# GpSimd's zero fill of the value pads and its scaling of two weight matrices change places in its queue

## The chip, the cores and the metric

One core of one Trainium2 chip. The metric is the device time of one execution of the whole program in microseconds (us); the median of several executions counts. The engines are TensorE (PE in the profile; PEld is its weight load), VectorE (DVE), ScalarE (ACT), GpSimd (POOL) and SyncE (SP), which issues the transfers. Each engine runs its own queue of instructions in order; they meet at semaphores.

## The reference, cut to what matters

Tokens x of shape 2 x 256 x 256 (two batches) pass three blocks, each added to x behind a layer normalisation. First, four layers of self attention, cross attention and a gated MLP with 1024 hidden values. Second, an attention over the 16 tokens before each token, with sigmoid weights. Third, a feed-forward block whose weights are rounded to three values and whose tokens are rounded to 8 bits.

```
# block 1, end of its last layer l = 3 (per batch)
x = x + silu(h3 @ Wg.T) * (h3 @ Wu.T) @ Wd.T
xattn = rmsnorm(x, nf)                      # X0 += x * rstd * nf
# block 2: window attention of layernorm(X0)
tau = sigmoid(q . k_window / 4);  msg = sum_w tau * v_window
y = x + msg @ wo.T;  out = layernorm(y) * gamma + beta
# block 3, weights (gate, up, down)
scale = 1 / max(mean(abs(w)), 1e-5);  wq = clip(round(w * scale), -1, 1) / scale
```

## The kernel before, in words

Tokens lie on the 128 partitions; each batch has two tiles of 128 tokens (QT = 2), and every weight matrix lies in SBUF with its 256 input rows as two blocks (KT = 2). The order of work on each engine is written out by hand in `rest` of that engine, and the order of a queue is the order of the calls there. The stretch around the change is the MLP of the last layer (NL - 1 = 3) and what follows it.

The gate and up products of that MLP run in 16 units, numbered n = 8 b + f: batch b, block f of 128 hidden values. Of each unit, `split_high(l, n)` on ScalarE (line 1377) rounds the weights to a short format into `WFH`, `split_low(l, n)` on VectorE (line 2008) subtracts that from the weights in `WC` and gives the rest in `WFL`, `gate_up(l, b, f)` on TensorE (line 688) makes 12 products out of them, `gate` on ScalarE applies silu into `SG`, and `hidden(l, b, f)` on VectorE (line 2024) multiplies by the up half, which lies in PSUM, and gives `HID`. `gate_up` waits for `wl_set`, the semaphore of `split_low`. The tokens are split in the same way: `tokens_high(l, b)` and `tokens_low(l, b)` (line 2019, `HL`), the latter of which raises `hx_set`; with batch 1 of the last layer it stands at NL * B. `down` on TensorE (line 701) multiplies by Wd, and `residual` on VectorE (line 1945) adds the result in PSUM to `X`. `squares` and `mean_square` (ScalarE line 1297, VectorE line 1827, `ms`) and GpSimd's `rsqrt` (line 2605, `rstd`) give the scale of the last rmsnorm, and `add_layers` (line 2070) adds the result to `X0`.

VectorE's queue in batch 1's MLP reads: tokens_high(3, 1), split_low 10, tokens_low(3, 1), residual(3, 0, "y0"), split_low 11, mean_square(NL, 0, 0), hidden(1, 0), split_low 12, hidden(1, 1), split_low 13, hidden(1, 2), hidden(1, 3), split_low 14, add_layers(0), layernorm_stats, split_low 15, hidden(1, 4), hidden(1, 5), layernorm_apply, hidden(1, 6), hidden(1, 7), window_T(0) (line 2076, the copy of batch 0's transposed tokens from PSUM into `hT`), residual(3, 1, "y1").

GpSimd has five kinds of work there. `scale_ternary(w)` (line 2679) scales one of the three weight matrices of block 3, 128 x 2048, in place in `WF`; ScalarE's `ternary` makes three values out of each later (line 1460). `value_pads` (line 2672) fills with zeros the buffers in which block 2 spreads its values over strips of 32 columns, two fills of 128 x 1536 in `AQ`; VectorE's `window_middle_v` and ScalarE's `window_v` wait for its semaphore `vz_set`. `weigh_last(b)` (line 2659, `ON<-X,bias`) multiplies the tokens by the weights of the last rmsnorm, behind `residual` of that batch. `rsqrt` and `ln_rsqrt` are powers of two columns. `add_beta(b)` (line 2665) adds beta to `X0` behind `an_set[b]`, that is behind layernorm_apply.

Of the kernel before, what the change touches and what calls it, by code (L numbers as in the profile page):

```python
# [15 lines left out]
B, L, D = 2, 256, 256  # L16
H, HD = 16, 16
NL = 4
# [71 lines left out]
def perceiver(nc, x_in, ctx_in, seg_in, wa_in, wb_in, wc_in, nrm_in, bias_in, vec_in, wt_in, wf_in, const_in, out):  # L90
    stack = ExitStack()
    with stack:
# [6 lines left out]
        def sem(name):  # L99
            return stack.enter_context(nc.semaphore(name))  # L100
# [121 lines left out]
        wh_set, wl_set, hh_set, hx_set = (sem(n) for n in ("wh_set", "wl_set", "hh_set", "hx_set"))  # L222
# [51 lines left out]
        def full(l, use):  # L274
            return d_full[uses[l, use] % DBANKS]
# [4 lines left out]
        def filled(l, use):  # L280
            return full(l, use), uses[l, use] // DBANKS + 1
# [5 lines left out]
        def emptied(l, use):  # L287
            return free(l, use), uses[l, use] // DBANKS + 2
# [2306 lines left out]
        def _(pool):  # L2595
# [7 lines left out]
            def rsqrt(l, i, b):  # L2603
                pool.wait_ge(ms_set[b], l * NORMS + i + 1)
                nc.gpsimd.tensor_tensor(rstd[:, i * B + b, :], ms[:, i * B + b, :], mhalf[:, :], ALU.pow)\  # L2605
                    .then_inc(rstd_set[b], 1)

            def ln_rsqrt(n):
                pool.wait_ge(ln_var[n % B], n // B + 1)
                nc.gpsimd.tensor_tensor(lrs[:, n, :], lve[:, n, :], mhalf[:, :], ALU.pow).then_inc(ln_rstd[n % B], 1)  # L2610
# [13 lines left out]
            def sines(l, b, t):  # L2624
                half = HD // 2
                pool.wait_ge(*emptied(l, f"qk{b}{t}"))
                q = QK[b][:, t, :].rearrange("p (m d) -> p m d", d=HD)
                r = RT[b][:, t, :].rearrange("p (m d) -> p m d", d=HD)

                m = H if l == b == 0 else 2 * H  # L2630
                for to, of in ((0, half), (half, 0)):
                    g = nc.gpsimd.tensor_tensor(r[:, 0:m, to:to + half], q[:, 0:m, of:of + half],
                                                sin[:, t, to:to + half].unsqueeze(1).broadcast_to([P, m, half]), ALU.mult)
                g.then_inc(sin_set[b], 1)

            def add_bo(l, b):
                if l == 0:
                    pool.wait_ge(x_kept[b], 1)
                else:
                    pool.wait_ge(*filled(l, f"n0{b}"))  # L2640
                    pool.wait_ge(ss_set[b], l * NORMS)
                pool.wait_ge(bias_ld, l * 16 + 16)
                x = X[:, 2 * b:2 * b + 2, :]
                nc.gpsimd.tensor_tensor(x, x, bias[:, 3 * D:4 * D].unsqueeze(1).broadcast_to([P, QT, D]), ALU.add)\
                    .then_inc(xbo_set[b], 1)

            def causal(l, r):

                pool.wait_ge(t_exp, l * ROUNDS + r + 1)
                t = min(r % 3, 1)  # L2650
                T = PTR[:, r % 2, :].rearrange("p (h k n) -> p h k n", k=t + 1, n=P)[:, :, t, :]
                nc.gpsimd.affine_select(T, T, [[0, 16 // (t + 1)], [1, P]], ALU.is_ge, 0.0, base=0, channel_multiplier=-1)\  # L2652
                    .then_inc(causal_set, 1)

            def weigh_last(b):

                pool.wait_ge(vec_ld, 16)
                pool.wait_ge(*emptied(NL - 1, f"y{b}"))
                nc.gpsimd.tensor_tensor(On[b][:, :, :], X[:, 2 * b:2 * b + 2, :], vec[:, 0:D].unsqueeze(1).broadcast_to([P, QT, D]),
                                        ALU.mult).then_inc(xn_set[b], 1)  # L2660

            def add_beta(b):
                pool.wait_ge(an_set[b], 1)
                x = X0[:, 2 * b:2 * b + 2, :]
                nc.gpsimd.tensor_tensor(x, x, vec[:, 2 * D:3 * D].unsqueeze(1).broadcast_to([P, QT, D]), ALU.add)\
                    .then_inc(beta_set[b], 1)

            def value_pads():

                pool.wait_ge(*filled(NL - 1, "cwo1"))  # L2670
                for b in range(B):
                    g = pool.memset(VPF[b], 0.0)
                g.then_inc(vz_set, 1)

            def scale_ternary(w):
                if w == 0:
                    pool.wait_ge(wf_ld, 16)
                    pool.wait_ge(mw_set, 1)
                nc.gpsimd.tensor_scalar(WF[:, w, :], WF[:, w, :], rw[:, w:w + 1], MAGIC, ALU.mult, ALU.add).then_inc(tern_step, 1)
# [30 lines left out]
            def layer(l, further):  # L2710
                causal(l, 5)
                rsqrt(l, 1, 1)
                if further:
                    all_blocks(l, 0)
                rsqrt(l, 2, 0)
                if further:
                    all_blocks(l, 1)
                rsqrt(l, 2, 1)
                rsqrt(l + 1, 0, 0)
                sines(l + 1, 0, 0)  # L2720
                sines(l + 1, 0, 1)
                rsqrt(l + 1, 0, 1)
                causal(l + 1, 0)
                sines(l + 1, 1, 0)
                sines(l + 1, 1, 1)
                causal(l + 1, 1)
                add_bo(l + 1, 0)
                causal(l + 1, 2)
                causal(l + 1, 3)
                rsqrt(l + 1, 1, 0)  # L2730
                add_bo(l + 1, 1)
                causal(l + 1, 4)
# [20 lines left out]
            def rest(further):  # L2753
                pool.wait_ge(seg_set, 1)
                causal(0, 4)
                causal(0, 5)
                add_bo(0, 1)
                rsqrt(0, 1, 1)
                if further:
                    all_blocks(0, 0)  # L2760
                rsqrt(0, 2, 0)
                if further:
                    all_blocks(0, 1)
                rsqrt(0, 2, 1)
                rsqrt(1, 0, 0)
                add_bo(1, 0)
                sines(1, 0, 0)
                sines(1, 0, 1)
                causal(1, 0)
                rsqrt(1, 0, 1)  # L2770
                add_bo(1, 1)
                sines(1, 1, 0)
                sines(1, 1, 1)
                causal(1, 1)
                causal(1, 2)
                causal(1, 3)
                rsqrt(1, 1, 0)
                causal(1, 4)
                for l in range(1, NL - 1):
                    layer(l, further)  # L2780


                causal(NL - 1, 5)
                rsqrt(NL - 1, 1, 1)
                if further:
                    all_blocks(NL - 1, 0)
                rsqrt(NL - 1, 2, 0)
                if further:
                    all_blocks(NL - 1, 1)
                scale_ternary(0)  # L2790
                rsqrt(NL - 1, 2, 1)
                weigh_last(0)
                scale_ternary(1)
                value_pads()
                rsqrt(NL, 0, 0)
                scale_ternary(2)
                ln_rsqrt(2)
                add_beta(0)
                weigh_last(1)
                rsqrt(NL, 0, 1)  # L2800
                ln_rsqrt(3)
                add_beta(1)
                ln_rsqrt(4)
                ln_rsqrt(6)
                ln_rsqrt(5)
                ln_rsqrt(7)


            with pool.If(nb < 1):
                rest(False)  # L2810
            with pool.Else():
                rest(True)
# [68 lines left out]
```

## Time and profile before

| | |
|---|---|
| time, median of 3 runs | 582.13 us |
| the three runs | 580.86, 582.13, 587.64 us |
| profiled execution: span from the first to the last instruction | 584.77 us |
| mean granted clock of TensorE, share of full speed | 0.982 |

The profiled execution has no time recorded beside its span; it is a further execution than the three timed ones, and its span lies 2.64 us above their median. The clock has two levels: 1.00 in the profile is 2.4 GHz and 0.50 is 1.2 GHz. All times on the engines below are counted from the start of the span. In a row of the timeline the first number is the start in us, the second the duration in us (of all instructions of the row together where it says x2 or more), and the bracket says how long the engine sat idle before it and what released it. Starts and durations of neighbouring instructions on an engine overlap a little, since the next is taken in before the last has left.

### The profile page before, as it was taken

To read this page: it belongs to the slowest core of one execution; us is meant where nothing else is said; L and a number is where in the kernel's file an instruction comes from. 1 tells how busy PE (TensorE), PEld (TensorE's weight loads), DVE (VectorE), ACT (ScalarE), POOL (GpSimd) and SP (SyncE) were. 2 spreads that over 40 slices of the span, in tenths; PEclk is the share of its full clock that TensorE was granted. 3 is DMA by queue.
4 is the path that set the end of the run, shared out by engine and by line. 5 is a ranking of instruction groups with operands and counts; after the bars stand their busy time and mean duration, and the time that the engine had idled before them with its cause. 6 is when DMAs were issued, how large, how long until landed. Compare 5 with 4: busy or idle time off the path is not lost.

```text
span 584.8 us, 15276 instructions
## 1 busy us (share of the span) xinstructions
PE 528.3 (90%) x6585; PEld 409.0 (70%) x6586; DVE 356.2 (61%) x669; ACT 282.2 (48%) x509; POOL 116.2 (20%) x125
## 2 busy tenths in 40 slices
PE   4988898999998988999998989999989989899765
PEld 2666665988676656988766649987766669887514
DVE  5977356566564655665745474573755546752796
ACT  1165654623346456433445636243574666326542
POOL 5241200022332100021622000021621001621100
PEclk9999999999999999999999989999999989999977
DMA  8300080010500100200501200203101100000001
GB/s 324 151 2 2 3 322 4 14 61 1 217 38 3 39 36 3 73 0 2 216 2 39 75 1 1 73 1 142 76 7 31 67 2 1 1 0 2 2 2 40
DMA packets 4682, 30.38 MB, mean 52 GB/s; under 512 B 1153, under 2 KB 1665, under 8 KB 2818
## 3 DMA queue, kind: packets, MB, share of 16 engines
q1 hardware_dynamic: 4610, 29.35, 13.5%
q8 instruction: 54, 0.88, 0.6%
q14 instruction: 18, 0.15, 0.1%
HBM read 28.82 MB, written 0.52 MB: 50 GB/s over the span
## 4 chain that ended last, share of the span: by engine, by line
PE 73%; DVE 13%; ACT 9%; issue 2%; POOL 1%; DVEq 0%; ACTq 0%; POOLq 0%
PE psD L345 15%; PE QD L688 13%; PE psD L701 10%; PE QD L442 7%; DVE AQ L1904 5%; PE QD L482 5%; ACT PTR L1331 4%; PE psD L339 3%; PE psD L502 3%; PE psD L688 2%; PE psD L523 2%; PE psD L509 2%; PE QD L475 2%; PE psD L383 2%; DVE MX L1901 2%
## 5 line engine op out<-in xcount | busy, mean ns | idle before, releaser
L1331 ACT ACTIVATE PTR<-QD 128x2048 f32<-128x2048 f32 x40 | 74.9, 1873 | 56.4 <-PE QD L482 47.5
L1904 DVE TENSOR_REDUCE AQ<-QD 128x8 f32<-128x2048 f32 (+1 forms) x24 | 55.0, 2291 | 27.7 <-PE QD L442 27.5
L688 PE MATMUL QD<-HH,WFH 128*128 128x256 f32 x224 | 69.1, 309 | 1.7 <-DVE WFL L2008 1.7
L2605 POOL TENSOR_TENSOR rstd<-ms,mhalf 128x2 f32<-128x2 f32 x26 | 19.2, 737 | 250.0 <-DVE ms L1827 246.8
L688 PE MATMUL QD<-HL,WFH 128*128 128x256 f32 x224 | 63.3, 283 | 0.0
L688 PE MATMUL QD<-HH,WFL 128*128 128x256 f32 x224 | 63.3, 283 | 0.0
L1901 DVE TENSOR_REDUCE MX<-QD 128x16 f32<-128x2048 f32 x16 | 36.7, 2293 | 39.6 <-PE QD L442 39.6
L2008 DVE TENSOR_TENSOR WFL<-WC,WFH 128x512 fp32r<-128x512 f32 x64 | 46.5, 757 | 20.0 <-ACT WFH L1377 19.4
L701 PE MATMUL psD<-WC,HID 128*128 128x256 f32 x256 | 58.5, 382 | 0.0
L345 PE MATMUL psD<-WAB,hT 128*128 128x256 f32 (+1 forms) x152 | 53.2, 488 | 0.9 <-DVE hT L1842 0.9
L701 PEld LDWEIGHTS psD<-WC,HID 128*128 128x128 f32 x256 | 47.6, 190 | 7.2 <-issue 1.0
L2652 POOL TENSOR_SCALAR_AFFINE_SELECT PTR<-PTR 128x1024 f32<-128x1024 f32 (+1 forms) x24 | 34.5, 1438 | 88.3 <-ACT PTR L1331 88.3
L1377 ACT ACTIVATE WFH<-WC 128x512 fp32r<-128x512 f32 x64 | 40.2, 629 | 24.4 <-PE QD L688 23.8
L442 PE MATMUL QD<-AQ 32*128 32x128 f32 (+1 forms) x1024 | 46.5, 312 | 0.0
L688 PEld LDWEIGHTS QD<-HH,WFH 128*128 128x128 f32 x224 | 42.8, 191 | 4.9 <-DVE WFL L2008 2.4
L688 PEld LDWEIGHTS QD<-HH,WFL 128*128 128x128 f32 x224 | 42.8, 191 | 1.7 <-issue 1.4
L688 PEld LDWEIGHTS QD<-HL,WFH 128*128 128x128 f32 x224 | 42.8, 191 | 0.0
L442 PEld LDWEIGHTS QD<-AQ 32*128 32x128 f32 x1024 | 35.2, 186 | 7.7 <-issue 5.5
L1297 ACT ACTIVATE hs<-X 128x256 f32<-128x256 f32 x48 | 19.5, 409 | 42.6 <-DVE X L1945 42.6
L1339 ACT ACTIVATE QO<-psD 128x512 f32<-128x512 f32 (+1 forms) x40 | 20.5, 513 | 36.7 <-PE psD L502 19.0
L345 PEld LDWEIGHTS psD<-WAB,hT 128*128 128x128 f32 x152 | 27.9, 196 | 14.7 <-issue 10.8
L345 PE MATMUL psD<-WAB,oT 128*128 128x256 f32 x144 | 35.4, 389 | 3.0 <-ACT oT L1343 3.0
(186 smaller groups left out, 992.2 us busy)
## 6 DMA issues: line engine op xcount, KB each, us to landing
WC<-in_wc SPq DMA_DIRECT2D x4, 3072.0 KB, 10.2
WAB<-in_wa SPq DMA_DIRECT2D x4, 1024.0 KB, 6.4
WAB<-in_wb SPq DMA_DIRECT2D x4, 1024.0 KB, 4.8
WF<-in_wf SPq DMA_DIRECT2D x1, 3072.0 KB, 11.3
bias<-in_bias SPq DMA_DIRECT2D x4, 512.0 KB, 5.7
WAB<-in_wt SPq DMA_DIRECT2D x1, 1024.0 KB, 7.4
X<-in_x SPq DMA_DIRECT2D x2, 256.0 KB, 2.7
out_x<-X SPq DMA_DIRECT2D x4, 128.0 KB, 2.4
```

The lines of the kernel that those rows point to most:

```text
L345: mm = pe.matmul(bank(l, use)[:, col:col + n], lhs(k), rhs(k), start=(k == 0), stop=(k == KT - 1))
L442: mm = pe.matmul(quad[a][:, at:at + keys], QKT[b][rows(a), s, q * P:(q + 1) * P], QKT[b][rows(a), s, L:L + keys], start=False, stop=True, ...
L482: mm = pe.matmul(quad[a][:, at:at + P], QKT[b][rows(a), s, L + k * P:L + (k + 1) * P], Q2[rows(a), n * P:(n + 1) * P], start=(at == 0), st ...
L688: mm = pe.matmul(S[:, w * L:(w + 1) * L], wp[:, m, :], hp[:, k, :], start=(k == 0 and j == 0), stop=(k == KT - 1 and j == 2))
L701: mm = pe.matmul(bank(l, use)[:, t * D:(t + 1) * D], AT[b][:, f, t * P:(t + 1) * P], Wd[:, f, :], start=(f == 0 and t == 0), stop=(f == FT ...
L1331: nc.scalar.activation(PTR[:, r % 2, :], QD[:, :], ACT.Exp, scale=SCALE if r < SELF_ROUNDS else 1.0).then_inc(t_exp, 1)
L1339: nc.scalar.activation(OA[:, 0:n], bank(l, use)[:, 0:n], ACT.Copy).then_inc(free(l, use), 1)
L1377: nc.scalar.activation(w_high(n), WCt[:, :, f * P:(f + 1) * P], ACT.Copy).then_inc(wh_set, 1)
L1901: v = dve.tensor_reduce(MX[:, :, ss[0] // 2, :].rearrange("p t (r c) -> p r c t", r=SG_H)[:, :, at:at + 2, :], QD[:, :].rearrange("p (r s ...
L1904: v = dve.tensor_reduce(QKR[b][:, t, 0, h, MAXROW].rearrange("p (s r) -> p r s", r=SG_H), QD[:, :].rearrange("p (r s n) -> p r s n", r=4, ...
L2008: dve.tensor_tensor(w_low(n), WCt[:, :, f * P:(f + 1) * P], w_high(n), ALU.subtract).then_inc(wl_set, 1)
L2652: nc.gpsimd.affine_select(T, T, [[0, 16 // (t + 1)], [1, P]], ALU.is_ge, 0.0, base=0, channel_multiplier=-1)\
```

## The change

In GpSimd's queue `value_pads` moves ahead of `weigh_last(0)` and gets one more wait: for `hx_set` at NL * B, which is the end of `tokens_low(NL - 1, 1)`, batch 1's last rounded tokens. `scale_ternary(1)` moves from behind `weigh_last(0)`, and `scale_ternary(2)` from behind `rsqrt(NL, 0, 0)`, to behind `add_beta(0)`. No instruction is added to an engine but that wait, and none is taken away.

```
@@ def value_pads():
                 pool.wait_ge(*filled(NL - 1, "cwo1"))
+                pool.wait_ge(hx_set, NL * B)
                 for b in range(B):
                     g = pool.memset(VPF[b], 0.0)
                 g.then_inc(vz_set, 1)
@@ def rest(further):   # of GpSimd
                 scale_ternary(0)
                 rsqrt(NL - 1, 2, 1)
+                value_pads()
                 weigh_last(0)
-                scale_ternary(1)
-                value_pads()
                 rsqrt(NL, 0, 0)
-                scale_ternary(2)
                 ln_rsqrt(2)
                 add_beta(0)
+                scale_ternary(1)
+                scale_ternary(2)
                 weigh_last(1)
                 rsqrt(NL, 0, 1)
```

## Rows read from the trace of the kernel before

**Rows 1.** The page: busy time of each engine (share of the span) and instructions.
```profile
PE 528.3 (90%) x6585; PEld 409.0 (70%) x6586; DVE 356.2 (61%) x669; ACT 282.2 (48%) x509; POOL 116.2 (20%) x125
```

**Rows 2.** The chain of waits that ended last, 504 to 522 us: start, us, what.
```profile
504.04 4.39 DVE ms L1827
...
508.60 3.10 PE QD L688 x24
...
518.46 3.46 PE psD L701 x16
```

**Rows 3.** Timeline of PE around the change and at the end.
```profile
500.77 0.47 PE L688 MATMUL QD<-HH,WFH 128*128 128x256 f32 x1
...
506.58 0.28 PE L688 MATMUL QD<-HL,WFH 128*128 128x256 f32 x1
508.60 0.36 PE L688 MATMUL QD<-HH,WFH 128*128 128x256 f32 x1 [1.75 <-DVE WFL L2008]
...
578.99 2.16 PE L819 MATMUL psD<-WC,HID 128*128 128x256 bf16 x16
```

**Rows 4.** Timeline of POOL, 490 to 532 us.
```profile
492.35 1.98 POOL L2679 TENSOR_SCALAR WF<-WF,rw 128x2048 f32<-128x2048 f32 x1 [20.52 <-DVE rw L2165]
...
501.99 1.31 POOL L2659 TENSOR_TENSOR ON<-X,bias 128x512 f32<-128x512 f32 x1 [5.87 <-DVE X L1945]
503.27 2.50 POOL L2679 TENSOR_SCALAR WF<-WF,rw 128x2048 f32<-128x2048 f32 x1
505.70 2.71 POOL L2672 MEMSET AQ<- 128x1536 f32 x2
508.52 0.70 POOL L2605 TENSOR_TENSOR rstd<-ms,mhalf 128x2 f32<-128x2 f32 x1
509.20 1.99 POOL L2679 TENSOR_SCALAR WF<-WF,rw 128x2048 f32<-128x2048 f32 x1
...
515.79 1.30 POOL L2665 TENSOR_TENSOR X<-X,bias 128x512 f32<-128x512 f32 x1 [0.85 <-DVE hs L2041]
522.79 1.30 POOL L2659 TENSOR_TENSOR ON<-X,bias 128x512 f32<-128x512 f32 x1 [5.70 <-DVE X L1945]
```

**Rows 5.** Timeline of DVE, 488 to 548 us.
```profile
492.38 0.69 DVE L1945 TENSOR_TENSOR X<-X,psD 128x512 f32<-128x512 f32 x1 [0.22 <-PE psD L345]
...
499.83 0.68 DVE L2019 TENSOR_TENSOR HL<-hT,HH 128x512 fp32r<-128x512 f32 x1
501.15 0.69 DVE L1945 TENSOR_TENSOR X<-X,psD 128x512 f32<-128x512 f32 x1 [0.64 <-PE psD L701]
503.25 0.75 DVE L2008 TENSOR_TENSOR WFL<-WC,WFH 128x512 fp32r<-128x512 f32 x1 [1.40 <-ACT WFH L1377]
504.04 4.39 DVE L1827 TENSOR_SCALAR ms<-ss 128x2 f32<-128x2 f32 x1
505.70 2.73 DVE L2024 TENSOR_TENSOR HID<-SG,QD 128x256 f32<-128x256 f32 x1
...
506.96 1.47 DVE L2008 TENSOR_TENSOR WFL<-WC,WFH 128x512 fp32r<-128x512 f32 x1
...
509.76 1.97 DVE L2008 TENSOR_TENSOR WFL<-WC,WFH 128x512 fp32r<-128x512 f32 x1
...
517.04 0.42 DVE L2024 TENSOR_TENSOR HID<-SG,QD 128x256 f32<-128x256 f32 x1 [1.33 <-ACT SG L1385]
...
518.82 0.68 DVE L2076 COPY hT<-psD 128x512 f32<-128x512 f32 x1
...
523.62 0.49 DVE L1827 TENSOR_SCALAR ms<-ss 128x2 f32<-128x2 f32 x1 [0.97 <-ACT hs L1297]
```

**Rows 6.** Timeline of ACT, 480 to 590 us.
```profile
534.81 2.01 ACT L1460 ACTIVATE WAB<-WF,negmagic 128x2048 bf16<-128x2048 f32 x1
```

**Rows 7.** Busy time by stretch; after the engines, PEclk is the granted clock.
```profile
555.00:562.00 7.00, 5.71 (x18) 1.84 (x16) 6.69 (x22) 2.75 (x4) 0.69 (x1) 0.54 0.01 2
...
572.00:580.00 8.00, 6.87 (x48) 5.17 (x48) 6.39 (x13) 1.28 (x2) 0.00 (x0) 0.57 0.07 20
```

More of the change, by code:

```diff
@@ L2670, in value_pads @@
                 pool.wait_ge(*filled(NL - 1, "cwo1"))
+                pool.wait_ge(hx_set, NL * B)
                 for b in range(B):
@@ L2791, in rest @@
                 rsqrt(NL - 1, 2, 1)
+                value_pads()
                 weigh_last(0)
-                scale_ternary(1)
-                value_pads()
                 rsqrt(NL, 0, 0)
-                scale_ternary(2)
                 ln_rsqrt(2)
                 add_beta(0)
+                scale_ternary(1)
+                scale_ternary(2)
                 weigh_last(1)
```

## The prediction

> **What bounds the kernel now.** I read the page first: TensorE is busy for 90% of the span and GpSimd for 20% [rows 1], so a change of GpSimd's queue can only count where GpSimd holds something up. Next I read the chain of waits around the change. It runs on TensorE from 501 us, leaves it, goes through one VectorE instruction on two columns, `mean_square(NL, 0, 0)`, that is recorded with 4.39 us, and comes back to TensorE at 508.60 [rows 2]. The timeline of TensorE shows what this costs. Units 8 to 11 are 48 products from 500.77 on, the last of which starts at 506.58, one every 0.12 us behind the first; unit 12 could start at 506.70. It starts at 508.60, released by `split_low` [rows 3]. That is 1.90 us. The 24 products of units 12 and 13 then take 3.10 us in the chain [rows 2] against 24 x 0.12 = 2.88 us, so that restarting costs up to 0.2 us more; from the last product's start the refill itself is 0.08 us (the first is recorded with 0.36 us, its successors with 0.28), and I take that. The stall is worth 1.98 us.
>
> Then why did VectorE take so long? The timeline of GpSimd beside that of VectorE answers. GpSimd works without a gap from 501.99 to 508.41: `weigh_last(0)`, `scale_ternary(1)`, the two fills of `value_pads` [rows 4]. `mean_square` starts at 504.04, inside the scaling, and is released at 508.43, 0.02 us after the fills end [rows 5]. The four instructions behind it start at 505.70 to 506.96, that is once the scaling (to 505.77) is over and at their ordinary spacing (0.33 + 0.60 + 0.33 us), and all end at 508.43 too [rows 5]. So I read two holds: the scaling keeps `mean_square` from starting its work, and the fills keep it from leaving, with everything behind it in the queue. The `split_low` of units 12 and 13 are among these, hence TensorE's wait. Two other rows have the same look: `split_low` 14 starts at 509.76 under `scale_ternary(2)` (to 511.19) and takes 1.97 us, and a `mean_square` at 523.62 takes 0.49 us and ends at 524.11, with `weigh_last(1)` ending at 524.09 [rows 4, 5].
>
> **The change, part by part.** No work is added, so the sum is made of positions.
>
> *The fills.* They now wait for `tokens_low(3, 1)`, which ends at 499.83 + 0.68 = 500.51 [rows 5]. GpSimd takes some 0.1 us to go (0.09 from 508.43 to 508.52 at `rsqrt` [rows 4, 5]), so they run from 500.6 to 500.6 + 2.71 = 503.3. Queued behind the new wait on GpSimd are `weigh_last(0)` and `rsqrt(NL, 0, 0)`. The first goes from 501.99 to 503.3 at the earliest. VectorE asks for both only in `add_layers(0)`, which stands four `hidden` and three `split_low` further on, behind the one of 509.76 [rows 5], so that 1.3 us are covered; without this cover they would be paid in full. In the window of the fills VectorE has one instruction, the residual at 501.15, one of whose inputs lies in PSUM, and from 503.25 `split_low` 11. The same residual at 492.38 ran its ordinary 0.69 us under a scaling [rows 4, 5]. No row shows it under a fill: bounds are 0 and its release at the end of the fill (rivals). I take 0, by that nearest row.
>
> *What holds mean_square afterwards.* `split_low` 11 starts at 503.25 as before, since ScalarE gives its input then; in the trace it is hardly longer (0.75 us) beside a GpSimd instruction that starts 0.02 us later and pays 0.5 us itself (2.50 against 1.98) [rows 4, 5]. I expect the same of `weigh_last(0)`: 503.3 + 1.3 + 0.5 = 505.1. `mean_square` at 504.04 is held until then, 0.7 us earlier than the end of its present first hold, and with no fill behind it it leaves at once. Then `hidden(1, 0)` at 505.1, `split_low` 12 from 505.4 to 506.1. `rsqrt(NL, 0, 0)` follows on GpSimd at 505.2 for 0.7 us [rows 4]; if it goes ahead of `split_low` 12 that one ends at 505.9 + 0.6 = 506.5. TensorE wants it at 506.70 and starts 0.17 us behind its release (508.60 - 508.43 [rows 3, 5]), so at 506.3 to 506.7. `split_low` 13 follows within 1.0 us (0.33 + 0.60 + the start), at 507.5, and is wanted at 506.70 + 1.44 = 508.1. So nothing new is late, by a margin that may be none at unit 12, and all of 1.98 us is gained there. Bounds of this step: 1.98 and, if `split_low` 11 goes second, 1.7 (rivals).
>
> *scale_ternary(2) leaves 509.20.* It held `split_low` 14 by 1.97 - 0.68 = 1.3 us, but TensorE had units 12 and 13 until 511.7 and `down` behind it. Nothing is gained or lost.
>
> *Both scalings behind add_beta(0).* `add_beta(0)` starts at 515.79 now [rows 4], so 1.98 us earlier at 513.8; it ends at 515.1. If layernorm's chain also moves up by what VectorE no longer loses at `split_low` 14, it can be a further 1.3 us earlier. The scalings run from 515.1 to 519.1 at 1.98 us each [rows 4], to 520.1 with 0.5 us of contention each. Queued behind them is `weigh_last(1)`, which waits for the residual of batch 1 and starts at 522.79 now [rows 4], 520.8 after the shift: cover of 0.7 to 1.7 us, without which the rest of the scaling would be paid. The takers of the scaled weights are ScalarE's `ternary`; the first runs at 534.81 [rows 6], more than 12 us later, also after the shift. On VectorE the instructions in that window are `hidden(1, 6)` (517.04 now), `hidden(1, 7)` and the copy of `window_T(0)` (518.82) [rows 5], all with an input in PSUM. The row of 492.38 says that they aren't held; the bound on the other side is a rival. `value_pads` stands out of the way of everything that waits for `vz_set`, which it already did.
>
> *Where the gain goes.* From 508.60 to 521.92, the end of `down`, the chain stays on TensorE [rows 2], so all of that and what it releases comes earlier by 1.98 us. The sum: 0 + 1.98 + 0 + 0 = 1.98 us, of which I take 1.9, as the restart is counted with 0.08 us. Against the span: 584.77 - 1.9 = 582.9. Against the median, which lies 2.64 us below that span, I assume that the timed runs have the same stall, since nothing in it depends on the clock: 582.13 - 1.9 = 580.2.
>
> One rule of the notes speaks on the holds. The Trainium skill, page "GPSIMD Engine Reference", section "Key points", says that GpSimd shares its SBUF interfaces with VectorE and contends with VectorE instructions that have two SBUF inputs or run in a two-port mode. By it the residual, `hidden` and the copy are free, as the row of 492.38 has it, and it lowers the chance of the two rivals on them. But by it `split_low` 11, with two SBUF inputs, contends with a fill too, where the rows let `split_low` 13 start on time under one; the time by that rule is the second rival's, 580.4.
>
> **Rivals.** *Fills hold the residual.* If any VectorE instruction is kept from running until 503.3, the residual ends at 504.0 instead of 501.84; `weigh_last(0)` runs from 504.1 to 505.9 with contention, `mean_square` leaves then, `hidden(1, 0)` and `split_low` 12 end at 506.9, and at 507.3 if `rsqrt` goes between. TensorE loses 0.7 us of the 1.98: gain 1.3, time 580.8. For it: `mean_square` was kept to the end of the fills. Against: the row of 492.38, and the on-time starts at 505.70 to 506.96 under the fills.
>
> *weigh_last goes before split_low 11.* The fills end at 503.3, a tie with 503.25. If GpSimd keeps its turn, as it did from 503.27 to 508.41, `weigh_last(0)` ends at 504.7 and `split_low` 11 at 505.3. TensorE wants it at 505.26 (unit 11, twelve products ahead of 506.70) and starts 0.17 us behind its release: 0.2 late, plus 0.08 for the restart. Gain 1.7, time 580.4.
>
> *The scalings hold hidden and the copy.* If PSUM readers are held after all, `hidden(1, 6)` waits until the scalings end, and is through with 0.33 us and the release 0.5 us later, between 518.3 (add_beta at its earliest) and 520.6. `down` of the last four units ends at 521.9 now [rows 2], 519.9 after, and wants unit 6 half of 3.46 us before, at 518.2. TensorE loses 0.1 to 2.4 us; with the late ends the change comes to nothing: 582.1. Against it stands the row of 492.38.
>
> *The clock: slower.* TensorE falls to 1.2 GHz in some stretches: most of 555 to 562 us (0.54) and of 572 to 580 (0.57) [rows 7]. The first is 7 x 0.46 / 0.5 = 6.4 us at half speed. A fall like it that comes while TensorE is the bound (508 to 522 us) costs 3.2 us: net 1.3 slower, 583.4. It decides from 4 us of TensorE-bound work at 1.2 GHz, since half of that eats the gain. What the granted clock does with a schedule 2 us earlier no row tells. In the tail the same question has a smaller price: TensorE's last products (578.99, sixteen in 2.16 us [rows 3]) begin about the end of the slow stretch. If the last 4 us of that stretch, which I take as TensorE's on the chain, ran at full speed, they would take 2 us less; if those last products ran at half speed throughout, up to 1.5 us more.
>
> **How the numbers follow.** Forecast, 1.8 to 2.0 us gained: 0.55 (580.1 to 580.3). weigh_last first: 0.14 (580.4). Residual held: 0.10 (580.8). Scalings hold VectorE: 0.05 (582.1). Clock in the TensorE-bound stretch: 0.07 (583.4, slower). Clock in the tail otherwise placed: 0.09 (578.2 to 581.7). The range takes in all but the clock in the TensorE-bound stretch, and its lower end, the tail's, also covers that the runs before lie as much as 1.3 us below their own median: 578.2 to 582.5. A change of 2% is 11.6 us, about what a measurement of this kernel can tell from no change; no case comes near it on either side: faster 0.01, same 0.98, slower 0.01.
>
> **What would show it.** Right: the fills at 500.6 to 503.3 with an ordinary 0.69 us residual under them; `weigh_last(0)` right behind them with some 1.8 us; a `mean_square` of about 1 us ending with it; TensorE without the wait for `split_low` at unit 12; the scalings behind `add_beta(0)` with ordinary `hidden` and copy beside them. Wrong: a new TensorE wait at unit 11 or 12, a residual or copy of over 1 us, `weigh_last(1)` held by the second scaling, or the slow stretches of the clock elsewhere.

## The result, and the profile after

The changed kernel runs in 582.47 us, the median of 20 runs (580.19 to 584.98). The kernel before, also run 20 times, has a median of 584.63 us (580.86 to 588.25), 2.5 us above the median of its first three runs. The ratio of the two is 0.9959, 95% interval 0.9939 to 0.9978: a gain of 2.4 us, 1.3 to 3.6 us. The interval leaves out 1.00, so the gain is clear of the scatter; it is far below 2%.

The page of the profile after, where [rows 1] stood before:

```profile
PE 521.8 (90%) x6585; PEld 405.7 (70%) x6586; DVE 353.7 (61%) x669; ACT 282.3 (49%) x509; POOL 116.0 (20%) x125
```

The span is 578.8 us against 584.77, which is 6.0 us less. Only a third of that is the effect of the change. The chain of waits after, in the form of [rows 2], lets one split it:

```profile
498.19 8.62 PE QD L688 x72
506.81 3.45 PE psD L701 x16
...
513.57 3.46 PE psD L701 x16
```

Units 8 to 13 are one piece of 72 products now, 8.62 us from the start of unit 8 to `down`. Before, the chain has them in pieces:

```profile
501.12 1.44 PE QD L688 x12
...
511.70 3.45 PE psD L701 x16
```

That is 511.70 - 501.12 = 10.58 us, 1.96 us more. The other 4 us aren't of the change. 501.12 - 498.19 = 2.93 us were there before the stretch begins, and some 1.06 us come behind it (the last VectorE instruction starts at 575.30 instead of 581.25, 5.95 us earlier in all). Busy time by stretch, last but two the granted clock, first of the kernel before and then of the one after, gives the reason:

```profile
340.00:355.00 15.00, 12.99 (x157) 8.20 (x150) 8.73 (x15) 6.26 (x9) 0.69 (x1) 0.89 0.01 1
468.00:483.00 15.00, 13.46 (x141) 9.89 (x140) 7.00 (x15) 10.64 (x21) 0.69 (x1) 0.89 0.01 2
```

```profile
340.00:355.00 15.00, 13.00 (x175) 9.28 (x168) 9.08 (x17) 7.38 (x11) 0.69 (x1) 1.00 0.00 1
465.00:480.00 15.00, 12.99 (x146) 10.12 (x145) 8.66 (x15) 10.36 (x20) 0.69 (x1) 1.00 0.01 2
...
557.00:567.00 10.00, 5.81 (x23) 2.09 (x21) 9.52 (x20) 5.60 (x7) 0.00 (x0) 0.83 0.00 0
567.00:575.00 8.00, 5.93 (x63) 4.47 (x60) 7.64 (x15) 2.34 (x3) 0.00 (x0) 1.00 0.06 20
```

The execution before had TensorE at 1.2 GHz for part of two stretches in layers where both kernels are the same, and for most of 555 to 562 and of 572 to 580 us [rows 7]; the one after had none of these, and one partial fall at 557 to 567. One execution of each is no measure of a 2 us change; the stretch from unit 8 to `down`, at full clock in both, is.

The timeline of GpSimd after, for [rows 4] (its lines stand one further down in the changed kernel, 2673 for 2672 and 2680 for 2679):

```profile
497.70 2.70 POOL L2673 MEMSET AQ<- 128x1536 f32 x2 [4.52 <-DVE HL L2019]
500.36 1.81 POOL L2659 TENSOR_TENSOR ON<-X,bias 128x512 f32<-128x512 f32 x1
502.28 0.70 POOL L2605 TENSOR_TENSOR rstd<-ms,mhalf 128x2 f32<-128x2 f32 x1
...
509.87 1.28 POOL L2665 TENSOR_TENSOR X<-X,bias 128x512 f32<-128x512 f32 x1 [1.44 <-DVE hs L2041]
511.12 3.92 POOL L2680 TENSOR_SCALAR WF<-WF,rw 128x2048 f32<-128x2048 f32 x2
517.89 1.30 POOL L2659 TENSOR_TENSOR ON<-X,bias 128x512 f32<-128x512 f32 x1 [2.84 <-DVE X L1945]
```

And that of VectorE, for [rows 5]:

```profile
498.22 0.69 DVE L1945 TENSOR_TENSOR X<-X,psD 128x512 f32<-128x512 f32 x1 [0.64 <-PE psD L701]
500.31 0.69 DVE L2008 TENSOR_TENSOR WFL<-WC,WFH 128x512 fp32r<-128x512 f32 x1 [1.40 <-ACT WFH L1377]
501.11 1.09 DVE L1827 TENSOR_SCALAR ms<-ss 128x2 f32<-128x2 f32 x1
502.11 0.41 DVE L2024 TENSOR_TENSOR HID<-SG,QD 128x256 f32<-128x256 f32 x1
502.44 0.68 DVE L2008 TENSOR_TENSOR WFL<-WC,WFH 128x512 fp32r<-128x512 f32 x1
...
512.14 0.42 DVE L2024 TENSOR_TENSOR HID<-SG,QD 128x256 f32<-128x256 f32 x1 [2.35 <-ACT SG L1385]
...
513.92 0.68 DVE L2076 COPY hT<-psD 128x512 f32<-128x512 f32 x1
```

What to see: `mean_square` (line 1827) takes 1.09 us instead of 4.39, and is gone at 502.20, just behind `weigh_last(0)` (502.17). The fills (497.70 to 500.40) lie over a residual that takes its ordinary 0.69 us. The two scalings (511.12 to 515.04) lie over a `hidden` and over the copy from PSUM, both of ordinary length. `weigh_last(1)` waits 2.84 us for its residual behind the scalings, so that they are covered.

### The profile page after: what moved, and what is told of

Same layout as the page of the kernel before. It is cut to its first block, busy times and chain, and to the rows that moved or that the text cites. A ratio compares the mean times of both kernels' runs of the same rounds, so it can differ in the third digit from the quotient of the medians.

```text
span 578.8 us, 15277 instructions
## 1 busy us (share of the span) xinstructions
PE 521.8 (90%) x6585; PEld 405.7 (70%) x6586; DVE 353.7 (61%) x669; ACT 282.3 (49%) x509; POOL 116.0 (20%) x125
## 4 chain that ended last, share of the span: by engine, by line
PE 75%; DVE 12%; ACT 9%; issue 2%; POOL 1%; DVEq 0%; ACTq 0%; POOLq 0%
PE psD L345 16%; PE QD L688 14%; PE psD L701 10%; PE QD L442 7%; DVE AQ L1904 5%; PE QD L482 5%; ACT PTR L1331 4%; PE psD L339 3%; PE psD L502 3%; PE psD L688 2%; PE psD L523 2%; PE psD L509 2%; PE psD L383 2%; PE QD L475 2%; DVE MX L1901 2%
## 5 line engine op out<-in xcount | busy, mean ns | idle before, releaser
L2008 DVE TENSOR_TENSOR WFL<-WC,WFH 128x512 fp32r<-128x512 f32 x64 | 44.1, 696 | 19.4 <-ACT WFH L1377 18.6
```

The source lines that it names most:

```text
L2008: dve.tensor_tensor(w_low(n), WCt[:, :, f * P:(f + 1) * P], w_high(n), ALU.subtract).then_inc(wl_set, 1)
```

## The experiments

All were run beside the kernel before; ratios are to that, with the 95% interval. Most of these intervals are wider than the effects and take in 1.00, so that the gains below are mostly read from the traces, one profiled execution each. Since single executions differ by the clock elsewhere, the trace gives a second measure for each: from the start of unit 8 to the start of `down` in the chain, 10.58 us before and 8.62 us at best. I call the excess over 8.62 the loss; before it is 1.96 us. TensorE's granted clock was 1.00 over this stretch in every trace whose loss is given.

**Each half of the change alone.** The fills moved, the scalings left:

```
 rsqrt(NL - 1, 2, 1)
+value_pads()              # with the new wait
 weigh_last(0)
 scale_ternary(1)
-value_pads()
 rsqrt(NL, 0, 0)
```

> Only the fills move (with their wait); the scalings keep their places behind weigh_last(0) and behind rsqrt(NL, 0, 0). Theory of two holds (a scaling keeps mean_square from starting its work, a fill keeps it from leaving): GpSimd's train is now fills, weigh_last(0), second scaling, and ends some 7 us after the fills' start. mean_square stands 3.5 us behind the fills' start and is held by weigh_last(0) and, if GpSimd keeps its turn, by the scaling, 3 us; no fill follows, so it leaves then. The split_low of unit 12 ends about 1 us later, 1.3 to 1.6 us too late for TensorE: of 1.98 us about 0.5 is gained. If VectorE gets its turn between weigh_last(0) and the scaling: mean_square 1.1 us as after the whole change, but split_low 12 meets the scaling and is held by it; also a TensorE wait, 1 to 1.5 us. Rival (the fills alone are the cost, wherever the scalings stand): no TensorE wait, full gain of 1.9 us.

Ratio 0.9996 (0.9974 to 1.0018). The timeline of VectorE in this run:

```profile
500.81 1.09 DVE L1827 TENSOR_SCALAR ms<-ss 128x2 f32<-128x2 f32 x1
501.81 0.41 DVE L2024 TENSOR_TENSOR HID<-SG,QD 128x256 f32<-128x256 f32 x1
502.14 2.22 DVE L2008 TENSOR_TENSOR WFL<-WC,WFH 128x512 fp32r<-128x512 f32 x1
```

and of GpSimd and TensorE:

```profile
501.85 1.97 POOL L2680 TENSOR_SCALAR WF<-WF,rw 128x2048 f32<-128x2048 f32 x1
```

```profile
504.42 0.39 PE L688 MATMUL QD<-HH,WFH 128*128 128x256 f32 x1 [0.79 <-DVE WFL L2008]
```

`mean_square` got through between `weigh_last(0)` and the scaling, and `split_low` 12, with two inputs in SBUF, was held by the scaling until 503.82 and took 0.54 us more. The chain's stretch is 9.67 us, the loss 1.05 us, so this half gains 0.9 by the trace: the second of the two courses named, with a recorded wait of 0.79 us where I had 1 to 1.5. The rival (fills alone) fell.

The scalings moved, the fills left behind `weigh_last(0)` and without the wait:

```
 weigh_last(0)
-scale_ternary(1)
 value_pads()
 rsqrt(NL, 0, 0)
-scale_ternary(2)
 ln_rsqrt(2)
 add_beta(0)
+scale_ternary(1)
+scale_ternary(2)
```

> Only the scalings move behind add_beta(0); the fills stay behind weigh_last(0), without the new wait. Theory of two holds: the fills lie from the end of weigh_last(0), 0.75 us ahead of mean_square, to 1.96 us behind its start. mean_square is recorded with some 2 us; hidden(1, 0) starts on time, within 0.3 us of it, since a fill lets work go on, and all leave with the fills' end, 0.5 us ahead of TensorE's need. No TensorE wait at unit 12: the whole 1.9 us is gained by this half alone. Rival of one hold (nothing runs on VectorE until the fills end): hidden(1, 0) starts only with the fills' end, split_low 12 ends 1.0 us behind that, TensorE waits some 0.6 us, gain 1.3 us.

Ratio 0.9971 (0.9943 to 0.9999), loss 0. In this run the fills lie from 503.77 to 506.48. VectorE's timeline:

```profile
504.59 1.93 DVE L1827 TENSOR_SCALAR ms<-ss 128x2 f32<-128x2 f32 x1
504.86 1.66 DVE L2024 TENSOR_TENSOR HID<-SG,QD 128x256 f32<-128x256 f32 x1
505.65 0.86 DVE L2008 TENSOR_TENSOR WFL<-WC,WFH 128x512 fp32r<-128x512 f32 x1
506.26 0.42 DVE L2024 TENSOR_TENSOR HID<-SG,QD 128x256 f32<-128x256 f32 x1
```

`mean_square` starts at its time and leaves with the fills' end; `hidden` starts 0.27 us after it and not at 506.5, and `split_low` 12, started at 505.65, leaves at 506.51, 0.03 us after the fills end, so that its work was done under them. That is what tells two holds from one. This half alone takes all 1.96 us off the path (the 72 products are one piece of 8.62 us again).

**The same train in another order.** The kernel before, `value_pads()` ahead of `scale_ternary(1)`:

```
 weigh_last(0)
+value_pads()
 scale_ternary(1)
-value_pads()
 rsqrt(NL, 0, 0)
```

> Before with one exchange: the fills stand ahead of the second scaling, not behind it; the train of GpSimd is as long as before (5.2 us behind weigh_last(0)). Theory of two holds: mean_square leaves when the fills end, 2 us behind its start, with hidden(1, 0) and split_low 12 worked off meanwhile; split_low 13 meets the scaling and is held to its end, 1 us late or less: TensorE waits 0 at unit 12 and 0.5 to 0.7 us at unit 13, gain 1.3 us. Rival of one hold by the whole train: mean_square recorded with some 4.4 us as before, TensorE waits 1.8 us at unit 12, no gain.

Ratio 0.9977 (0.9948 to 1.0006). `mean_square` is recorded with 1.93 us; `split_low` 13, held by the scaling, with 2.33 us, and TensorE waits at unit 13:

```profile
502.15 2.33 DVE L2008 TENSOR_TENSOR WFL<-WC,WFH 128x512 fp32r<-128x512 f32 x1
```

```profile
504.54 0.39 PE L688 MATMUL QD<-HH,WFH 128*128 128x256 f32 x1 [0.22 <-DVE WFL L2008]
```

The chain's stretch is 9.09 us, the loss 0.47 us, the gain 1.5 us. GpSimd is busy for as long as before (116.2 us in both), so the length of its train isn't the cost; its order is.

**GpSimd untouched.** On VectorE `mean_square(NL, 0, 0)` moves behind `split_low` 13:

```
 split_low(NL - 1, 11)
-mean_square(NL, 0, 0)
 hidden(NL - 1, 1, 0)
 split_low(NL - 1, 12)
 hidden(NL - 1, 1, 1)
 split_low(NL - 1, 13)
+mean_square(NL, 0, 0)
```

> GpSimd as before; on VectorE mean_square(NL, 0, 0) moves from ahead of hidden(1, 0) to behind split_low 13. Theory of two holds, with the fill's hold on mean_square alone and not on instructions with one write: split_low 12 waits for the end of the scaling (0.6 us), runs under the fills and leaves with an ordinary duration, so does split_low 13; mean_square is held at the end for about 1 us, where no one needs it. No TensorE wait, full gain of 1.9 us with GpSimd's queue untouched. Rival (a fill keeps any VectorE instruction from leaving): split_low 12 is recorded until the end of the fills and TensorE waits 1.7 us as before, no gain.

Ratio 0.9967 (0.9942 to 0.9992), loss 0. The fills lie at 503.80 to 506.52 as in the kernel before; VectorE beside them:

```profile
503.20 1.22 DVE L2008 TENSOR_TENSOR WFL<-WC,WFH 128x512 fp32r<-128x512 f32 x1 [0.37 <-ACT WFH L1377]
504.34 0.41 DVE L2024 TENSOR_TENSOR HID<-SG,QD 128x256 f32<-128x256 f32 x1
504.67 0.68 DVE L2008 TENSOR_TENSOR WFL<-WC,WFH 128x512 fp32r<-128x512 f32 x1
505.27 1.28 DVE L1827 TENSOR_SCALAR ms<-ss 128x2 f32<-128x2 f32 x1
```

A `split_low` runs and leaves under a fill in its ordinary 0.68 us; only `mean_square` is kept, now at no one's cost. So the fill holds one kind of instruction, and the others were held by standing behind it.

**The change without its wait.**

```
 pool.wait_ge(*filled(NL - 1, "cwo1"))
-pool.wait_ge(hx_set, NL * B)
```

> The whole change without its new wait for hx_set. The fills then run 3.7 us earlier, right behind rsqrt(3, 2, 1). Theory of two holds: normalise(3, 2, 1), which multiplies SBUF tokens by a column in two-port form and starts at that rsqrt's end, can't leave before the fills end, 2.7 us later; TensorE's transposes of batch 1 (line 339) wait for it, 1.9 us, and everything behind them is as late. The gain at unit 12 (1.9 us) is paid back there: the time of before within 0.4 us. Rival (the wait isn't needed for speed, since a fill holds only what the scaling had already stopped): no such TensorE wait, the gain of the whole change stays.

Ratio 1.0025 (0.9993 to 1.0056). The loss behind unit 8 is 0, but ahead of it the fills (494.90 to 497.60) meet `normalise`, two instructions:

```profile
494.99 3.00 DVE L1833 TENSOR_SCALAR hs<-X,rstd 128x256 f32<-128x256 f32 x2 [0.49 <-POOL rstd L2605]
```

```profile
498.05 0.66 PE L339 MATMUL psD<-const,hs 128*128 128x128 f32 x4 [1.98 <-DVE hs L1833]
```

They take 3.00 us instead of 0.62, and TensorE waits 1.98 us. So the fills can't move ahead of `weigh_last(0)` without the wait: it puts the fills where VectorE has no instruction that they hold.

**Doubtful prices.** The kernel before with wider fills (2048 columns each):

```
-g = pool.memset(VPF[b], 0.0)
+g = pool.memset(AQ[b][:, 0:2048], 0.0)
```

> Before, with each fill over 2048 columns instead of 1536 (the 512 more are unused there and never read). By the fill's 1.36 us per 1536 columns the two take 0.9 us longer. Theory of two holds: mean_square is recorded with 5.3 instead of 4.4 us and TensorE's wait at unit 12 grows from 1.75 to 2.65 us; 0.9 us slower than before. Rival (the wait is set by something that only ends at the same time): it stays 1.75 us.

Ratio 1.0003 (0.9966 to 1.004), which can't tell 0.9 us. The trace can (a row each of GpSimd, VectorE and TensorE):

```profile
506.25 3.57 POOL L2672 MEMSET AQ<- 128x2048 f32 x2
504.57 5.28 DVE L1827 TENSOR_SCALAR ms<-ss 128x2 f32<-128x2 f32 x1
510.01 0.36 PE L688 MATMUL QD<-HH,WFH 128*128 128x256 f32 x1 [2.63 <-DVE WFL L2008]
```

The chain's stretch is 11.48 us and the loss 2.86 us, 0.90 more than before. The stall follows the end of the fills.

And with the fills cut down to 2 columns, which leaves the value pads unfilled and the result unusable:

```
-g = pool.memset(VPF[b], 0.0)
+g = pool.memset(VPF[b][:, 0:2], 0.0)
```

> Before, with the fills cut to 2 columns each, so that the value pads aren't zero. Splits the 1.98 us between the two holds. Theory of two holds: mean_square leaves with the end of the scaling, 1.7 us behind its start; hidden(1, 0) and split_low 12 need 1.0 us more, and TensorE waits 0.1 to 0.3 us at unit 12: gain 1.6 to 1.8 us. So the scaling's hold alone would cost nearly nothing and the fills' hold costs it all. Rival (the second scaling is the cost): TensorE still waits over 1 us.

Ratio 0.9993 (0.9962 to 1.0025). `mean_square` leaves at about the scaling's end (1.83 us) and unit 12 starts 0.1 us late, as expected, but now the third scaling starts 2.6 us behind `mean_square`'s start, not 5.2, and meets `split_low` 13:

```profile
505.26 2.18 DVE L2008 TENSOR_TENSOR WFL<-WC,WFH 128x512 fp32r<-128x512 f32 x1
```

```profile
507.49 0.39 PE L688 MATMUL QD<-HH,WFH 128*128 128x256 f32 x1 [0.75 <-DVE WFL L2008]
```

TensorE waits 0.75 us at unit 13; the chain's stretch is 9.82 us, the loss 1.20 us and the gain 0.76, half of what I expected. The expectation had looked only at unit 12. It means that the fills don't cost it all: take them away and the scalings cost 1.2 us by themselves.

**The same hold elsewhere.** In layer 1 the chain passes a `mean_square` of 1.28 us under GpSimd's masking of 128 x 2048. On top of the change, for l = 1 only:

```
-mean_square(l, 0, 1)
 biased_v(l, 0)
+mean_square(l, 0, 1)
```

> The whole change, and in layer 1 alone VectorE's mean_square(1, 0, 1) moved behind biased_v(1, 0). There the trace shows the same hold on the chain: mean_square recorded with 1.28 us, leaving with the end of GpSimd's masking of 128 x 2048, and ahead of the maxima for which TensorE waits 1.44 us. Theory: biased_v, with an input in PSUM, isn't held and runs during the masking; the maxima start some 0.7 us earlier, TensorE waits 0.8 us instead of 1.44: 0.6 us less than the whole change, ratio to before 0.995. Rival (another instruction of the two is late anyway, or rsqrt behind mean_square): no change against the whole change.

Ratio 0.9944 (0.9912 to 0.9976). VectorE in layer 1:

```profile
158.44 0.88 DVE L1860 SCALAR_TENSOR_TENSOR VA<-psD,rstd,bias 128x256 f32<-128x256 f32 x2 [0.88 <-PE psD L345]
159.24 0.80 DVE L1827 TENSOR_SCALAR ms<-ss 128x2 f32<-128x2 f32 x1
159.95 2.28 DVE L1904 TENSOR_REDUCE AQ<-QD 128x8 f32<-128x2048 f32 x1
```

TensorE's wait for the maxima falls from 1.44 to 0.65 us. To set it beside the change itself, both ran once more on one chip:

> The changed kernel itself once more, beside the next run on the same chip: ratio to before 0.994 to 0.998; no TensorE wait for split_low in the last layer. Rival: its gain was of the chip and not of the change, ratio 1.00.

> The change with biased_v(1, 0) ahead of mean_square(1, 0, 1), once more, on the same chip as the changed kernel: 0.6 to 0.8 us less than that by the traces, ratio to before 0.001 lower; TensorE waits 0.6 us for the maxima of layer 1. Rival: no difference, as something else in layer 1 is then last.

The change: 0.9953 (0.9930 to 0.9976), median 583.5 us. With the layer 1 exchange: 0.9915 (0.9883 to 0.9946), median 580.59 us of 7 runs only. Both intervals lie below 1.00. They overlap each other, so the times don't show that the exchange adds anything. The traces do: with it the products behind the maxima start 0.8 us earlier, and unit 8 of the last layer 0.8 us earlier too (500.65 against 501.46 us, in the two executions that reach layer 1 at the same time), so nothing gives it back on the way. The 2.2 us that the ratios differ by is more than that accounts for, and its cause stays open.

## Why the prediction was right or wrong, point by point

*The bound and the price.* The stall of TensorE at unit 12 was the cost, 1.98 us by my count and 1.96 us by the two chains. I took 1.9; measured is 2.4, with 1.9 inside its interval. That the gain isn't given back anywhere held too: both chains run 4.89 us apart from `down` on (518.46 and 513.57) until the window attention's last values (547.15 and 542.26).

*The base was off.* I subtracted from 582.13 us, the median of three runs; over 20 runs it is 584.63. The predicted 580.2 is therefore 2.3 us below the measured 582.47, which lies inside the range by 0.03 us only: that the time fell inside is luck. The gain, 1.9 against 1.96 us in the traces, is not. The range took its upper end from the rivals and had nothing for the scatter of the base upwards, though one of the three runs was 587.64. There was a second sign: the profiled execution's span of 584.77 us. In the timed runs whose span is recorded the time is 1.7 to 1.8 us above the span, so by this estimate that execution took about 586.5 us, 4.4 above the base.

*The two holds* are shown by the runs, as behaviour and not as to its reason inside the chip: work goes on under the fills, and leaving waits (scalings alone, and the exchange on VectorE); the stall moves with the fills' end (wider fills). The Trainium skill, page "GPSIMD Engine Reference", section "Key points", names as contending those VectorE instructions that have two SBUF inputs or a two-port mode. For scalings the runs agree: `split_low` is held (2.22 us), `hidden` and the copy from PSUM aren't. For fills that short form is too wide: `split_low` with two SBUF inputs ran in 0.68 us under one, and the measurement decides. So the kind of GpSimd instruction counts as well. What a fill did hold, `mean_square` and `normalise`, has one SBUF tensor as input; no row shows in which mode these ran.

*The fills' new place.* Forecast 0.1 us behind `tokens_low`, over a residual that isn't held: 0.69 us. The rival of a held residual fell.

*What holds mean_square afterwards.* Forecast `weigh_last(0)` of 1.8 us and a `mean_square` of about 1 us: 1.81 and 1.09. One step missed: I allowed 0.4 us in case `rsqrt` held `split_low` 12. It ran beside it at 502.44 in 0.68 us (`rsqrt` from 502.28 to 502.98), so the margin at unit 12 was larger than I gave it.

*weigh_last ahead of split_low 11.* It didn't happen. Its argument, that GpSimd keeps its turn as from 503.27 to 508.41, was a wrong reading: with the fills moved alone, `mean_square` went through at the boundary of two GpSimd instructions. What looked like a kept turn was the second hold.

*Both scalings behind add_beta(0)* were covered, by 2.84 us ahead of `weigh_last(1)` where I gave 0.7 to 1.7, since they took 3.92 us for both without contention and `add_beta(0)` came at the early end.

*The clock.* The slower rival didn't come: 1.00 from 495 to 550 us. One of the signs of being wrong did, slow stretches elsewhere, but in the tail only, and in sum to the good: 1.06 us behind the stretch in the profiled run. It is a matter of the execution; the twenty runs have mean clocks from 0.985 to 0.997.

What I didn't see is that one half of the change was enough. The scalings behind `add_beta(0)` remove the loss without the fills or the wait; the other half gains 0.9 us alone, and moving the fills cost 2.0 us upstream in the run that left the wait out.

## What to carry to other kernels

When a tiny instruction is recorded with microseconds, look at what GpSimd did until the very moment it ended, and at what stood behind it: a two-column step that is held keeps a whole queue from being seen as done. Then ask which order, on either engine, puts GpSimd's long steps beside instructions that read PSUM, and the held kind where no one waits behind it; an exchange on VectorE alone took the same 1.96 us off the chain here as the rearranging of GpSimd. Take the base from more than three runs when the effect is smaller than their scatter.

## What the runs showed of the hardware

A fill on GpSimd kept `mean_square` (SBUF to SBUF, one tensor and constants, 128 x 2) and `normalise` (the same with 128 x 256) from leaving until it ended: `mean_square` was recorded with 1.93 us under fills alone, 4.39 and 5.28 us under a scaling and then fills, the two `normalise` together with 3.00 us. It didn't slow one with two SBUF inputs (0.68 us) or one with an input in PSUM (0.69 us). VectorE's instructions left in order: one `hidden` of 0.41 us was recorded with 1.66 us for the one ahead of it.

A scaling on GpSimd kept an instruction with two SBUF inputs from working until it ended, and that one took 0.54 us more (2.22 us with a scaling that ended 1.68 us after its start). The one that came second paid: `weigh_last(0)`, started 0.05 us behind a `split_low`, took 1.81 instead of 1.3 us. A GpSimd instruction on two columns, `rsqrt` of 0.70 us, didn't hold a `split_low` that started 0.16 us behind it (0.68 us).
